# Selection of tokens for eight experts: loads, first and last steps, the search for the threshold and the sum of the places rearranged

### What is the reference?

```python
def _L0_tok_ref(x, w1, ..., w12, alpha, gamma):
    ecg, pcg = x[:, :, :, 0], x[:, :, :, 1]
    # _attn: softmax(q k^T / sqrt(8)) v; projections of 64 columns to 8 (q, k) or 64 (v)
    ...
    return jnp.concatenate([ecg_out, pcg_out], axis=-1)

def _L0_attn_ref(x, We1, be1, We2, be2, Wk1, bk1, Wk2, bk2):
    embs = jax.nn.relu(x @ We1 + be1) @ We2 + be2
    kq = jax.nn.relu(x @ Wk1 + bk1) @ Wk2 + bk2
    K, Q = (kq[..., :D_ATTN], kq[..., D_ATTN:])
    A = jax.nn.softmax(jnp.einsum('bqd,bkd->bqk', Q, K), axis=-1)
    return jnp.einsum('bqk,bkd->bqd', A, embs)

def _L0_ffn_ref(x, Wr, W1, b1, W2, b2):
    x_flat = x.reshape(N, Dd)                    # N = 16 * 512 = 8192, Dd = 128
    logits = x_flat @ Wr                         # 8 experts
    probs = jax.nn.softmax(logits, axis=0)       # over the tokens
    vals, idx = jax.lax.top_k(probs.T, C)        # C = 1024 tokens for each expert
    selected = x_flat[idx]
    h = jax.nn.gelu(jnp.einsum('ecd,edf->ecf', selected, W1) + b1[:, None, :], approximate=False)
    out_e = jnp.einsum('ecf,efd->ecd', h, W2) + b2[:, None, :]
    weighted = vals[..., None] * out_e
    output = jnp.zeros_like(x_flat).at[idx.reshape(-1)].add(weighted.reshape(-1, Dd))

h = _L0_tok_ref(x, ...)                          # x: 16 x 512 x 64 x 2
h = h + _L0_attn_ref(_layernorm(h), ...)
h = h + _L0_ffn_ref(_layernorm(h), ...)
```

### What does the change do?

- Constants are loaded in another order, and those of the search and of the first two experts in the turns of batches 1 to 4 instead of the turn of batch 15. ScalarE runs one small activation first and scales w_v later.
- The small constant of the variance is added on DVE, in the copy that was there; GpSimd only takes the power.
- For the last batch, products and transposes start on parts of their input, and the last logits go out ahead of the row store, half from ScalarE's queue.
- The search keeps its threshold in the candidates and has constants that are differences. The sums for the softmax's denominator move into steps 3 to 5.
- The two place arrays are summed by products with the identity that accumulate in PSUM, not by a DVE addition and transposes.
- All `keep_warm` products are gone.

```diff
@@ -135,9 +135,12 @@
     c["tok_col"] = np.tile(col.astype(np.float32).reshape(1, -1), (P, 1))
     c["tok_row"] = p.astype(np.float32)[:, None]
 
-    c["search"] = np.tile(np.concatenate(
-        [(np.arange(1, 4) - 0.5 * SEARCH_UNIT[i] / SEARCH_STEP[i]) * SEARCH_STEP[i]
-         for i in range(len(SEARCH_STEP))] + [PASS_AT]).astype(np.float32)[None, :], (P, 1))
+    at = [np.arange(1, 4) * SEARCH_STEP[i] - 0.5 * SEARCH_UNIT[i]
+          for i in range(len(SEARCH_STEP))]
+    moves = [at[i] - at[i - 1] if i % (HIGH_BITS // 2) else at[i]
+             for i in range(HIGH_BITS // 2)]
+    moves += [at[HIGH_BITS // 2]] + [at[i] - at[i - 1] for i in range(HIGH_BITS // 2 + 1, len(at))]
+    c["search"] = np.tile(np.concatenate(moves + [PASS_AT]).astype(np.float32)[None, :], (P, 1))
     bits = (np.arange(HI, dtype=np.float32).view(np.uint32) >> 16).astype(np.uint32)
     c["iota"] = np.repeat(bits * 65536 + bits, NC * B // 2).astype(np.uint32)\
         .view(np.int32).reshape(1, -1)
...
@@ -433,6 +441,10 @@
             for i in range(LOOP_END, B - OFF_MIN):
                 turn(i)
 
+        LATER = (1, 1, 1, 2, 3, 4)
+        for t in LATER:
+            assert not LOOP_FIRST <= t - off_of["AUG", 0] < LOOP_END
+
         w_in_s = [sem(f"w_in{s}") for s in range(2)]
 
         def load_expert(sp, e, s):
...
@@ -460,13 +472,12 @@
                     with nc.allow_non_contiguous_dma(reason="biases, once"):
                         sp.dma_start(dst, src).then_inc(sem_in, 16)
 
-            load(const_in, (
-                (ident[:, :], A["ident"]),
-                (w_stack[:, :, :], A["w_stack"].rearrange("j p n -> p j n"))))
+            load(stack_in, ((w_stack[:, :, :], A["w_stack"].rearrange("j p n -> p j n")),))
 
             def load_rest():
+                load(coef_in, ((coef[:, :], A["coef"]),))
                 load(const_in, (
-                    (coef[:, :], A["coef"]), (w_v[:, :], A["w_v"]),
+                    (ident[:, :], A["ident"]), (w_v[:, :], A["w_v"]),
                     (mixw[0:C, 0:1],
                      A["alpha"].rearrange("(a n) -> a n", a=1).to_broadcast([C, 1])),
                     (mixw[C:P, 0:1],
@@ -492,17 +503,27 @@
                 if isinstance(t, int) and t == 0:
                     load_rest()
 
-            def load_later_parts():
-
-                for dst, n in ((group, "group"), (before, "before"), (expert, "expert"),
-                               (search, "search"), (tok_col, "tok_col"),
-                               (tok_row, "tok_row")):
+            def load_selection(parts):
+
+                for dst, n in parts:
                     with nc.allow_non_contiguous_dma(reason="one column, once"):
                         sp.dma_start(dst[:, :], A[n]).then_inc(sel_in, 16)
-                sp.dma_start(iota[:, :, :].rearrange("p n c -> p (n c)").bitcast(I32),
-                             A["iota"].to_broadcast([P, HI * NC * B // 2])).then_inc(sel_in, 16)
+
+            def load_later_parts(t):
+
+                if t == LATER[0]:
+                    load_selection(((group, "group"), (before, "before")))
+                if t == LATER[1]:
+                    load_selection(((expert, "expert"), (search, "search")))
+                if t == LATER[2]:
+                    load_selection(((tok_col, "tok_col"), (tok_row, "tok_row")))
+                if t == LATER[3]:
+                    sp.dma_start(iota[:, :, :].rearrange("p n c -> p (n c)").bitcast(I32),
+                                 A["iota"].to_broadcast([P, HI * NC * B // 2]))\
+                        .then_inc(sel_in, 16)
                 for e in range(2):
-                    load_expert(sp, e, e)
+                    if t == LATER[4 + e]:
+                        load_expert(sp, e, e)
 
             def aug(t, k):
 
@@ -511,8 +532,8 @@
                 sp.dma_start(q_st[MAX_ROW:MAX_ROW + 6, buf(t), :, :]
                              .rearrange("r p (c q) -> r (p c) q", q=P),
                              nm_T[:, :]).then_inc(aug_in, 16)
-                if isinstance(t, int) and t == B - 1:
-                    load_later_parts()
+                if isinstance(t, int):
+                    load_later_parts(t)
 
             def store_h(m, k):
                 sp.wait_ge(h2_ok, after("M_H2", m) * NC)
@@ -521,25 +542,28 @@
                 sp.dma_start(dst, h2[:, :, :]).then_inc(h2_out, 16)
 
             def store_row(m, k):
-                if isinstance(m, int) and m == B - 1:
+                final = isinstance(m, int) and m == B - 1
+                if final:
 
                     sp.wait_ge(lgT_out, 16 * (B - 1))
                     for j in range(NC):
                         sp.dma_start(lgs[0:(B - 1) * E, j * P:(j + 1) * P],
                                      lg_d[0:B - 1, j, 0:E, :]).then_inc(sel_in, 16)
+                    sp.wait_ge(lgT_ok, after("M_LG_CP", m))
+                    sp.sem_inc(sp_waits, 1)
+                    for j in range(SP_LGS):
+                        sp.dma_start(lgs[m * E:(m + 1) * E, j * P:(j + 1) * P],
+                                     lgT[j * ROWS:j * ROWS + E, :]).then_inc(sel_in, 16)
                 sp.wait_ge(xn2_ok, after("M_XN2", m) * NC)
                 sp.sem_inc(sp_waits, 1)
                 sp.wait_ge(rowlg_ok, after("M_LGT_CP", m))
                 sp.sem_inc(sp_waits, 1)
                 dst = tab_d[bass.ds(m * L, L), :].rearrange("(c p) n -> p c n", p=P)
                 sp.dma_start(dst, row[:, :, :]).then_inc(row_out, 16)
+                if final:
+                    return
                 sp.wait_ge(lgT_ok, after("M_LG_CP", m))
                 sp.sem_inc(sp_waits, 1)
-                if isinstance(m, int) and m == B - 1:
-                    for j in range(NC):
-                        sp.dma_start(lgs[m * E:(m + 1) * E, j * P:(j + 1) * P],
-                                     lgT[j * ROWS:j * ROWS + E, :]).then_inc(sel_in, 16)
-                    return
                 sp.dma_start(lg_d[bass.ds(m, 1), :, :, :].rearrange("a j r t -> (a j r) t"),
                              lgT[:, :]).then_inc(lgT_out, 16)
 
@@ -551,7 +575,6 @@
 
             nc.gpsimd.memset(half_m[:, :], -0.5).then_inc(pool_const, 1)
             nc.gpsimd.memset(ones32[:, :], 1.0).then_inc(pool_const, 1)
-            pool.wait_ge(const_in, N_CONST)
 
             def own_wait():
 
@@ -593,20 +616,17 @@
                             p_sum[:, 2 * p:2 * p + 2, :], p_sum[:, 2 * p:2 * p + 2, :],
                             pT[:, kc, 2 * p:2 * p + 2, :], ALU.add).then_inc(sum_st[p], 1)
 
-            def rsqrt(v, r, v_ok, r_ok, n, m):
+            def rsqrt(v, r, v_ok, r_ok, n):
 
                 pool.wait_ge(v_ok, n)
                 own_wait()
-                nc.gpsimd.tensor_scalar(r[:, :], v[:, :], EPS, 1.0, ALU.add, ALU.mult)\
-                    .then_inc(r_ok, 1)
-                pool.wait_ge(r_ok, m * 2 + 1)
-                nc.gpsimd.tensor_tensor(r[:, :], r[:, :], half_m[:, :], ALU.pow).then_inc(r_ok, 1)
+                nc.gpsimd.tensor_tensor(r[:, :], v[:, :], half_m[:, :], ALU.pow).then_inc(r_ok, 1)
 
             def m_rstd(m, k):
                 if exists(m):
                     pool.wait_ge(xn_ok, after("M_XN", m, back=1) * NC)
                     own_wait()
-                rsqrt(var, rstd, var_ok, rstd_ok, after("M_STAT", m), m)
+                rsqrt(var, rstd, var_ok, rstd_ok, after("M_STAT", m))
 
             def m_hres(m, k):
 
...
@@ -629,11 +649,12 @@
 
         @block.scalar
         def _(act):
-            act.wait_ge(const_in, N_EARLY)
             act.wait_ge(pool_const, 2)
 
             def part(t, k):
 
+                if isinstance(t, int) and t == 0:
+                    act.wait_ge(coef_in, 16)
                 name, i = ("A_Q", k) if k < 2 else ("A_K", k - 2)
                 act.wait_ge(one_full, filled(name, t))
                 if exists(t):
@@ -647,6 +668,8 @@
 
             def part2_cast(t, k):
 
+                if isinstance(t, int) and t == 0 and k == FIRST_PART2:
+                    scale_v_weights()
                 act.wait_ge(rest_ok, after("REST", t, k))
                 if exists(t):
                     act.wait_ge(stack_ok, after("STACK", t, k, back=1))
@@ -742,8 +765,13 @@
                     act.wait_ge(lgT_out, after("STORE_ROW", m, back=1) * 16)
                 nc.scalar.copy(lgT[:, :], one_ps[BANKS["M_LG", 0][0]][:, 0:P])\
                     .then_inc(lgT_ok, 1)
-
-            scale_v_weights()
+                if isinstance(m, int) and m == B - 1:
+                    act.wait_ge(lgT_ok, after("M_LG_CP", m))
+                    for j in range(SP_LGS, NC):
+                        nc.scalar.dma_start(lgs[m * E:(m + 1) * E, j * P:(j + 1) * P],
+                                            lgT[j * ROWS:j * ROWS + E, :]).then_inc(sel_in, 16)
+
+            nc.scalar.activation(warm[:, :], ones32[:, 0:1], ACT.Identity).then_inc(act_const, 1)
             run_all(act, "act", {
```

(116 more changed lines are left out.)

### What does the profiler show before the change?

The page is one execution under the profiler, slowest core; times in us unless marked ns, Lnnn a source line. Parts: engine busy times, 40 slices in busy tenths (PEclk is TensorE's granted clock), DMA queues, the critical chain, the costliest instruction groups (busy, mean ns, idle before and its releaser), DMA issues.

```text
span 899.6 us, 14708 instructions
## 1 busy us (share of the span) xinstructions
PE 779.9 (87%) x4538; PEld 455.8 (51%) x4538; DVE 554.0 (62%) x1290; ACT 478.3 (53%) x787; POOL 514.0 (57%) x377
## 2 busy tenths in 40 slices
PE   3589999999999999999999996874779999998741
PEld 0223654654644544544545543542558877775531
DVE  3366888788788788788788783454885551322100
ACT  3526866866857857757758753431312543253330
POOL 2348458458458458468468462500005687888885
PEclk9999999999999999999999998995985887899766
DMA  2000010110110110110100105011001324445332
GB/s 51 12 13 1 13 41 1 41 40 1 41 40 2 39 39 0 39 30 9 39 27 12 41 7 152 17 31 33 0 1 33 65 43 69 69 68 98 39 39 27
DMA packets 48416, 30.67 MB, mean 34 GB/s; under 512 B 10349, under 2 KB 43885, under 8 KB 48237
## 3 DMA queue, kind: packets, MB, share of 16 engines
q1 hardware_dynamic: 37100, 21.37, 8.6%
q0 software_dynamic: 11264, 8.66, 7.2%
HBM read 15.98 MB, written 13.83 MB: 33 GB/s over the span
## 4 chain that ended last, share of the span: by engine, by line
PE 57%; POOL 15%; issue 11%; DVE 10%; DMA 2%; ACT 2%; SPq 2%; POOLq 0%; DVEq 0%; ACTq 0%
PE mmisc L1085 13%; POOL out L1583 9%; PE tmisc L1150 6%; PE mmisc L1104 5%; POOL g_sb L1575 5%; PE mmisc L937 4%; DVE nmax L773 3%; PE scores L1043 3%; PE tmisc L1116 3%; PE mmisc L1014 3%; PE tmisc L937 3%; PE scores L1060 3%; DVE flags L1389 2%; PE scores L1306 2%; PE mmisc L1031 2%
## 5 line engine op out<-in xcount | busy, mean ns | idle before, releaser
L773 DVE TENSOR_REDUCE nmax<-scores 128x2 f32<-128x1024 f32 x128 | 151.7, 1219 | 51.2 <-PE scores L1043 51.2
L592 POOL TENSOR_TENSOR p_sum<-p_sum,pT 128x1024 f32<-128x1024 f32 x64 | 149.9, 2353 | 5.7 <-POOL p_sum L592 5.7
L685 ACT ACTIVATE pT<-scores 128x1024 f32<-128x1024 f32 x128 | 129.5, 1030 | 14.0 <-PE scores L1060 13.3
L1085 PE MATMUL mmisc<-pT,v_sb 128*64 128x512 f32 x512 | 119.3, 609 | 1.0 <-issue 1.0
L1583 POOL DMA_INDIRECT out<-y,idx x64 | 104.0, 1625 | 24.7 <-issue 22.1
L1575 POOL DMA_INDIRECT g_sb<-table_scratch,idx x64 | 64.0, 1001 | 83.4 <-issue 82.7
L583 POOL TENSOR_TENSOR p_sum<-pT 128x1024 f32<-128x1024 f32 x32 | 75.6, 2364 | 50.9 <-ACT pT L685 50.8
L600 POOL TENSOR_SCALAR rstd<-var 128x4 f32<-128x4 f32 x32 | 6.2, 193 | 170.3 <-DVE var L830 170.3
L1631 ACT ACTIVATE hT<-scores,b 128x512 f32<-128x512 f32 x64 | 43.3, 687 | 100.6 <-PE scores L1707 100.6
L1717 PE MATMUL tmisc<-w,hT 128*128 128x128 f32 x512 | 65.5, 289 | 14.2 <-ACT hT L1631 14.2
L1717 PEld LDWEIGHTS tmisc<-w,hT 128*128 128x128 f32 x512 | 62.5, 203 | 18.9 <-ACT hT L1631 18.9
(11 more groups left out here) (185 smaller groups left out, 1581.6 us busy)
## 6 DMA issues: line engine op xcount, KB each, us to landing
table_scratch<-row SPq DMA_DIRECT2D x16, 272.0 KB, 2.6
xT<-in_x SPq DMA_DIRECT2D x16, 256.0 KB, 2.6
out<-h SPq DMA_DIRECT2D x16, 256.0 KB, 2.4
w<-in_w SPq DMA_DIRECT2D x16, 256.0 KB
iota_sb<-in_iota SPq DMA_DIRECT2D x1, 1024.0 KB
g_sb<-table_scratch,idx POOLq DMA_INDIRECT x64, 2.5
out<-y,idx POOLq DMA_INDIRECT x64, 3.3
logits_scratch<-lgT SPq DMA_DIRECT2D x15, 64.0 KB, 2.1
```

The costliest lines, as they stand in the source:

```text
L592: nc.gpsimd.tensor_tensor(p_sum[:, 2 * p:2 * p + 2, :], p_sum[:, 2 * p:2 * p + 2, :], pT[:, kc, 2 * p:2 * p + 2, :], ALU.add).then_inc(sum ...
L685: nc.scalar.activation(pT[:, kc, 2 * p:2 * p + 2, :], s_ps[BANKS["P2", k][0] - 4][:, :, :], ACT.Exp, scale=SC_T).then_inc(p_ok, 1)
L773: nc.vector.tensor_reduce(nmax[:, at:at + 2], s_ps[BANKS["P1", k][0] - 4][:, :, :], AX.X, ALU.max, negate=True).then_inc(max_ok, 1)
L1085: last = nc.tensor.matmul(ps[h * C:(h + 1) * C, :], v_sb[:, kc, a, :], pT[:, kc, a, :], start=kc == 0, stop=kc == NC - 1)
```

### How long did it take before?

| | us |
|---|---|
| median of 3 runs | 900.31 (898.57 to 901.92) |
| profiled execution | 901.42, its span 899.6 |
| busy: PE, DVE, POOL, ACT | 779.9, 554.0, 514.0, 478.3 |
| end of the first block, end of the search, first expert product | about 618, 662, 692 |

### What happened to the run time?

The edit saved 1.4% of the run time.

| | before | after |
|---|---|---|
| median, us | 899.44 (897.92 to 901.92, 4 runs) | 886.25 (885.9 to 888.21, 4 runs) |
| ratio, 95% interval | | 0.9855 (0.9827 to 0.9883) |
| span of the profiled execution, us | 899.6 | 884.1 |
| PE, DVE, POOL, ACT busy, us | 779.9, 554.0, 514.0, 478.3 | 750.1, 550.1, 506.6, 478.4 |

A forecast was written before the change was run, and what follows sets the result against it. The prediction took TensorE to fill the pipeline up to 600 us, with one engine at a time working at its ends and in the search. Terms: 1.9 + 0.5 + 4.5 + 0.5 less, 3.5 more: 3.9 less, 896.4 us, range 890 to 902.

The forecast's parts named there:

- the first one: Up to 600 us: TensorE fills a pipeline over 16 batches; the change acts at its two ends and in the search.
- Start: Kernel start: ScalarE's first copy waits for the product alone, at 6.5 instead of 8.44 us; about 1.9 us less.
- One GpSimd instruction less: In the pipeline: GpSimd loses a 0.19 us add per variance beside a busy TensorE; 0 to 2 us, say 0.5 less.
- Last batch: Last batch: products, variance, transposes and last logits all come earlier; together 4.5 us less.
- The shorter road of the last logits: Last batch: four issues behind a table store become two on each of two queues, without that store ahead; 2.1 us less.
- the variance: Last batch: without the GpSimd add and its gap, 0.3 us less.
- the transposes beside the normalisations: Last batch: transposes run beside the four normalisations; 0.7 us less.
- Starting the products at the first of four copies: Last batch: products start after the first of four copies (1.95 us for all) instead of the last; 1.4 us less.
- Search and places: After the pipeline: fifteen steps of 2.55 us at half clock, 0.6 more; eight place products replacing four transposes, 1.5 more.
- What is ahead of the search: Just before the search: zrow and rz go; 0.5 us less.
- Lists: After the places: 64 products start 0.5 us sooner but first run at 7 instead of 10 a microsecond; 1.4 more net.
- Expert stage: Behind the lists: same work, shifted; the strongest way to slower was TensorE staying cold into this stage, 906 us.

### Why was the prediction wrong?

**The main cause was not in the sum.** The measured gain is 13.2 us (899.44 to 886.25 us, ratio 0.9855, 0.9827 to 0.9883), and most of it comes from where sixteen loads (the constants of the search and the weights of the first two experts) stand on SyncE's queue. In the kernel before they were issued from 537.7 to 547.5 us, ahead of the store of the attention output of batch 12. DVE may not overwrite that buffer until the store has landed, at 551.5 us; it waited 7.5 us, and TensorE 6.3 us behind it. Then TensorE had 0.50 to 0.53 of the clock for six products, which took 5.4 us instead of 2.6. That is 9.1 us in the profile: 6.3 of idle time and 2.8 of half clock.

With the loads moved alone the kernel took 893.2 us instead of 900.2, and the stretch from the last query-row load (batch 15, at 537 us) to the first step of the selection was 9.1 us shorter. With them alone put back into the changed kernel it took 895.4 us, 9.2 more, and DVE waited 10.3 us for the store. With the whole block left in one piece but issued behind the three stores of that batch it took 891.5 us instead of 901.5 on its chip, and that stretch was 9.1 us shorter again. That last run had the same bytes some 2 us later and no wait, so what cost was the order of the issues and not the bytes by themselves; of the wait, at most 1.5 us can be traffic, since the store took 3.85 us to land and not the usual 2.4. With the block behind the first store only, DVE waited 6.4 us for the second, and the kernel took 896.9 us.

The step that failed was the first one: that TensorE fills the pipeline up to 600 us, so that there was nothing to win there beyond half a microsecond. The page before has the hint: in its 40 slices TensorE drops from 9 to 6 and 8 in the two slices from 540 to 585 us, and in the first of them the DMA share rises to 5 and its rate to 152 GB/s. The move of the loads stood in the list of changes, and the sum gave it no term. The other stretches of the profile up to the expert stage add up to 3.2 us less, near the 3.9 of the forecast, though by terms of which several missed in both directions.

The Trainium skill bears on this (Trainium Kernel Development and Optimization, Key Constraints): issuing DMAs from several engines "only saves the sequencer's issue time". The trace shows what that time can be: the sixteen issues took 9.8 us on SyncE, ahead of a store that an engine on the path waited for. No run here issues them from another engine.

**Start: the step right, its worth less.** ScalarE's first copy was forecast at 6.5 us instead of 8.44 and came at 6.68. Of these 1.8 us 0.9 are left at the last query-row load of the profiled pair. Profiles of one start scatter by more: at the last load of x the kernels with the new start are at 498.9 to 500.8 us and those with the old at 500.8 to 502.2.

**One GpSimd instruction less: small where it was looked for, more elsewhere.** Adding the variance's small constant on DVE was put at 0.5 us, as time of GpSimd. Its effect was on DVE. Without that instruction four normalisations of batch 14 start 0.3 us earlier, all ahead of a large GpSimd addition, and take 1.1 us instead of 3.15. With the loads in their old place DVE then waited for the store anyway, so it showed only once they were moved: it then gave 1.1 us on the path to the next logits store, and 0.3 in the last batch. This rests on the traces. The medians do not resolve it: on one chip the kernel took 891.1 us with the loads spread and this instruction gone, and 891.5 us with the loads behind the stores and the instruction still there.

**Last batch: 3.6 us, forecast 4.5.** The shorter road of the last logits (2.15) and the variance (0.3) came as forecast, the transposes beside the normalisations gave 0.6 (forecast 0.7). Starting the products at the first of four copies gave 0.5 and not 1.4: the chain still shows 1.46 us of copies ahead of them, three of the four, and 1.95 before. The code says why: these products write the PSUM bank that the third copy reads (in the kernel's table of banks `M_PV=0` and `M_TR.2=0`), so they wait for that copy whatever the first one does. The term was sized as if only the input mattered.

**Search and places: right in kind.** Without the idle products TensorE's clock was 0.50 all through; the search is 1.2 us longer (forecast 0.6), the places 1.2 (forecast 1.5). A plain step took 2.57 us, near the 2.55 of the forecast; what it left out are two steps that are not plain, the eighth (3.43 us instead of 3.15) and the last (2.57 instead of 2.30). What is ahead of the search gave 0.5, as forecast.

**Lists: the wrong reading.** 1.4 us were charged because the list products ran at 10 a microsecond in a window at 0.95 of the clock and at 7 in one at 0.50. Those were products of different shape, for one expert and for two. Products of the same group run at 20 or 21 in 2 us at 0.98 and at 0.50 alike, and the stretch became 0.6 us shorter. Even that is no sure gain of the change: in the kernel before five idle products ran ahead of the lists in 4.5 us and held them back, but in four of the five other kernels that have these products they took 2.5 to 3.5 us, and the stretch was as short as in the changed one (21.5 us).

**Expert stage.** 2.1 us of the profiled difference lie there, with no change in its code. Over eight profiled kernels it took 205.0 to 207.2 us, in no order that a part of the change explains. The mean granted clock was 0.85 in the changed kernel and 0.83 in the other seven, of which one took 205.3 us, so that does not order them either. With the idle products put back into the changed kernel the time was 886.1 us, so they are no part of the gain. What sets these 2 us stays open.

### What carries over to other kernels?

When a diff moves DMA issues, find the stores and loads that stand behind them on the same queue, and who waits for each: the block costs its issue time to any engine that needs what stands behind it, and here the half clock after TensorE's idle time added 2.8 us to 6.3. Read a "filled" pipeline slice by slice, its last turns above all, before giving it no term. When an early start is forecast for an instruction, check what it writes as well as what it reads. And compare rates at two clocks only for instructions of one shape.

### What did the runs show of the hardware?

- A DVE normalisation of 128x128 that takes 0.34 us took 2.37 us beside a GpSimd addition of 2.47 us. It was the fourth of its group and started 0.2 us after the addition had begun. In the four profiles where the group starts 0.3 us earlier, so that the fourth is started before the addition, none was long. The Trainium skill has the ground (GPSIMD Engine Reference, Specifications): GpSimd's interfaces to SBUF are shared with VectorE, with contention for DVE instructions in a 2-port mode or with two inputs in SBUF. The trace agrees that DVE is held up until about the end of the addition; the addition takes 2.44 to 2.49 us with or without the collision. It does not show the mode.
- TensorE had the full clock, then 6.3 us with next to nothing to do, and then 0.50 to 0.53 of the clock for 5.4 us before 1.00 came back.
- The small bf16 products of the lists ran as fast at 1.2 GHz as at 2.4: 16.69 us for 128 of them with part of it at 0.98, 16.63 us with all of it at 0.50.
- With the sixteen loads issued just ahead of it a row store took 5.33 us to land instead of 2.6, and DVE waited for it. With the same loads issued behind the stores, no engine waited for a store.
